# A post-norm Mamba and FFN block on one core: FFN rows turned by blocked loads and VectorE, and another order of the last tile

## The edit

The next tile's rows are no longer turned by TensorE in the FFN stage. After the row load eight more DMAs bring the same rows into the tile x1_blocks (the x1 tile of the first stage), with each run of 32 channels as a piece of 128 bytes, placed so that one VectorE transpose of 32x32 blocks gives the whole turned tile x1T in SBUF. ScalarE and VectorE make the two parts from it. The first tile is turned by TensorE as before. In the last tile channels 5 to 7 are added a half at a time, and the last two of the four normalisations go to ScalarE as scale and bias; a GpSimd product supplies the bias (VectorE gives the negated mean for it).

```diff
...
             step.wait(step.n)
             return layer_norm_tail(step, bn, mv, eps)
-        def layer_norm_tail(step, bn, mv, eps):
+        def layer_norm_tail(step, bn, mv, eps, half=0.5):
             tt, ts = nc.vector.tensor_tensor, nc.vector.tensor_scalar
             step.mark(tt(mv[:, 0, :], bn[:, :, 1], bn[:, :, 4], ALU.add))
             step.mark(tt(mv[:, 2, :], bn[:, :, 1], bn[:, :, 4], ALU.subtract))
             step.link(tt(mv[:, 1, :], bn[:, :, 2], bn[:, :, 5], ALU.add))
-            step.mark(ts(mv[:, 0, :], mv[:, 0, :], 0.5, None, ALU.mult))
+            step.mark(ts(mv[:, 0, :], mv[:, 0, :], half, None, ALU.mult))
             step.mark(tt(mv[:, 2, :], mv[:, 2, :], mv[:, 2, :], ALU.mult))
             step.link(ts(mv[:, 1, :], mv[:, 1, :], 1.0 / D, eps, ALU.mult, ALU.add))
             return nc.vector.scalar_tensor_tensor(out=mv[:, 1, :], in0=mv[:, 2, :], scalar=0.25,
...
+        SQ = 32
+        BLOCK_LOADS = 16 * KD * (P // SQ)
+        x1_blocks = x1[:].rearrange("p c n -> p (c n)").rearrange("p (k n) -> p k n", k=KD)
+        x1T = chk_xh[:, PART:].rearrange("p (k n) -> p k n", k=KD)
...
-        rsv_b = sb("rsv_b", [P, CH])
+        rsv_b, shift_b = sb("rsv_b", [P, CH]), sb("shift_b", [P, CH])
...
         with nc.Block() as block:
...
             def _(sp):
                 def load(at):
                     sp.dma_start(x1_in[:], rows(x1_dram, at)).then_inc(s_x1i, 16)
+
+                def load_blocks(at):
+
+                    flat = x1_dram.rearrange("n f -> (n f)")[bass.ds(at, TILE * D)]
+                    src = flat.rearrange("(m b k j a) -> j b k m a", b=SQ, k=KD, j=P // SQ, a=SQ)
+                    for j in range(P // SQ):
+                        for k in range(KD):
+                            dst = x1_blocks[j * SQ:(j + 1) * SQ, k, :].rearrange("b (m a) -> b m a", a=SQ)
+                            sp.dma_start(dst, src[j][:, k, :, :]).then_inc(s_blocks, 16)
                 def store(i, at):
                     sp.wait_ge(s_o, CH * i + CH)
...
                 sp.wait_ge(s_td, KD + B_DVE_BANKS)
                 sp.wait_ge(s_x1o, 16 * TILES + 1)
                 load(TILE * D)
+                load_blocks(TILE * D)
                 with sp.Fori(0, TILES - 2) as i:
                     at, at_next = sp.snap(i * (TILE * D)), sp.snap((i + 2) * (TILE * D))
                     store(i, at)
                     sp.wait_ge(s_kept, i + 2)
                     load(at_next)
+                    sp.wait_ge(s_turned, i + 1)
+                    load_blocks(at_next)
                 store(TILES - 2, (TILES - 2) * TILE * D)
                 i = TILES - 1
                 for n in range(2):
                     r = slice(2 * n, 2 * n + 2)
-                    sp.wait_ge(s_o, CH * i + 2 * n + 2)
+                    if n == 0:
+                        sp.wait_ge(s_o, CH * i + 2)
+                    else:
+                        sp.wait_ge(s_oact, 2)
                     sp.dma_start(rows(out, i * TILE * D)[:, r, :], o_sb[:, r, :]).then_inc(s_store, 16)
                 sp.wait_ge(s_store, 16 * (TILES + 1) + 1)
...
                         pe.wait_ge(s_h2, 16)
                         pe.wait_ge(s_w3, 16)
                     for j in range(KH):
-                        if more and j == TURN:
-                            turn(pe, i + 1)
                         channel(2, h2_sb, hB_hi, hB_lo, j)
                         if j >= BEHIND:
                             out_rows(j - BEHIND)
...
                         for j in range(KH - BEHIND, KH):
                             out_rows(j)
                     else:
-                        for j in range(KH - BEHIND, KH - 2):
-                            out_rows(j)
                         for half in (range(0, CH // 2), range(CH // 2, CH)):
-                            for j in range(KH - 2, KH):
+                            for j in range(KH - BEHIND, KH):
                                 out_rows(j, half)
                 pe.wait_ge(s_w[0], 16)
...
                         nc.scalar.activation(full[:, n % FULL, :], b[:], ACT.Gelu,
                                              scale=scale[:, 1 + n // KH, n % KH:n % KH + 1]).then_inc(s_gd, 1)
                         if more and n == 2 * KH + TURN - 1:
-                            turned_hi(act, i + 1)
+                            act.wait_ge(s_turned, i + 1)
+                            for k in range(KD):
+                                nc.scalar.activation(x1T_hi[:, k, :], x1T[:, k, :], ACT.Copy).then_inc(s_thi, 1)
                 with act.Fori(0, TILES - 1) as i:
                     tile(i, True)
                 tile(TILES - 1, False)
+                act.wait_ge(s_rsb, TILES + 1)
+                for c in range(CH // 2, CH):
+                    nc.scalar.activation(o_sb[:, c, :], o_sb[:, c, :], ACT.Identity, scale=rsv_b[:, c:c + 1],
+                                         bias=shift_b[:, c:c + 1]).then_inc(s_oact, 1)
             @block.gpsimd
             def _(pool):
...
                     pool.wait_ge(s_mvb, i + 1)
                     nc.gpsimd.tensor_tensor(rsv_b[:], mv_b[:, 1, :], eps[:, 3:4].broadcast_to([P, CH]),
                                             ALU.pow).then_inc(s_rsb, 1)
+                pool.wait_ge(s_rsb, TILES)
+                nc.gpsimd.tensor_tensor(shift_b[:], mv_b[:, 0, :], rsv_b[:], ALU.mult).then_inc(s_rsb, 1)
             @block.vector
             def _(dve):
...
                         nc.vector.tensor_tensor(lo, full[:, n % FULL, :], hi.bitcast(F32), ALU.subtract).then_inc(s_split, 1)
                     def gated(j):
-                        dve.wait_ge(s_ti, NBD * i + KD + j + 1)
+                        dve.wait_ge(s_ti, KH * i + KD + j + 1)
                         dve.wait_ge(s_gd, NBA * i + j + 1 + B_ACT_BANKS)
                         if j >= FULL:
                             dve.wait_ge(s_split, 3 * KH * i + j - FULL + 1)
...
                         nc.vector.tensor_copy(hi[:, n % KH, :], full[:, n % FULL, :]).then_inc(s_shi, 1)
                         dve.wait_ge(s_shi, 2 * KH * i + n - KH + 1)
                         lo(n, hi[:, n % KH, :], lo_[:, n % KH, :])
+                        if more and n == 2 * KH + TURN - 2:
+                            dve.wait_ge(s_blocks, BLOCK_LOADS * (i + 1))
+                            nc.vector.transpose(x1T.rearrange("p k n -> p (k n)"),
+                                                x1_blocks.rearrange("p k n -> p (k n)")).then_inc(s_turned, 1)
                         if more and n == 2 * KH + TURN - 1:
-                            turned_lo(dve, i + 1)
+                            for k in range(KD):
+                                dve.wait_ge(s_thi, KD * (i + 1) + k + 1)
+                                nc.vector.tensor_tensor(x1T_lo[:, k, :], x1T[:, k, :], x1T_hi[:, k, :].bitcast(F32),
+                                                        ALU.subtract).then_inc(s_td, 1)
                 def finish_last(i):
...
                     for n in range(2):
                         r = slice(2 * n, 2 * n + 2)
                         o = o_sb[:, r, :]
-                        dve.wait_ge(s_acc, KH * i + KH + 2 * n)
+                        dve.wait_ge(s_acc, KH * i + KH + BEHIND * n)
                         nc.vector.tensor_tensor(o, acc[n][:].rearrange("p (c n) -> p c n", c=2),
                                                 s3_b[:].unsqueeze(1).broadcast_to([P, 2, D]), ALU.mult).then_inc(s_accd, 1)
                         dve.wait_ge(s_accd, 2 * i + n + 2)
...
                         for c in range(2 * n, 2 * n + 2):
                             step.mark(nc.vector.bn_stats(bn_b[:, c, :], o_sb[:, c, :]))
                     step.wait(step.n)
-                    layer_norm_tail(step, bn_b, mv_b, EPS_LN).then_inc(s_mvb, 1)
+                    layer_norm_tail(step, bn_b, mv_b, EPS_LN, -0.5).then_inc(s_mvb, 1)
                     dve.wait_ge(s_rsb, i + 1)
-                    for c in range(CH):
+                    for c in range(CH // 2):
                         nc.vector.tensor_scalar(o_sb[:, c, :], o_sb[:, c, :], mv_b[:, 0, c:c + 1], rsv_b[:, c:c + 1],
-                                                ALU.subtract, ALU.mult).then_inc(s_o, 1)
+                                                ALU.add, ALU.mult).then_inc(s_o, 1)
                 def finish(i, more):
```

More of the change, by code:

```diff
@@ L1693, in post_ln_block @@
         s_kept = sem("x1_kept")
+        s_blocks = sem("x1_blocks_loaded")
+        s_turned = sem("x1_blocks_turned")
         s_gi = sem("ffn_act_item_ready")
@@ L1703, in post_ln_block @@
         s_o = sem("out_ready")
+        s_oact = sem("last_half_out_ready")
         s_store = sem("out_stored")
```

## What the kernel has to compute

```python
def ffn(x, w1_w, w1_s, w2_w, w2_s, h1_w, h1_s, h2_w, h2_s, w3_w, w3_s):
    h = silu(tlin(x, w1_w, w1_s)) * tlin(x, w2_w, w2_s)     # 256 -> 1024
    h = gelu(tlin(h, h1_w, h1_s), approximate=False)        # 1024 -> 1024
    h = gelu(tlin(h, h2_w, h2_s), approximate=False)        # 1024 -> 1024
    return tlin(h, w3_w, w3_s)                              # 1024 -> 256
# tlin(x, w, s) = einsum('bsi,oi->bso', x, w) * s, w in {-1, 0, 1} times a factor
x1 = layernorm(x + mamba_and_mlp(x))
out = layernorm(x1 + ffn(x1))
```

## The kernel as it stood

| What | Before |
|---|---|
| median of 3 runs | 1231.9 us |
| the profiled execution's own time | 1230.64 us |
| its span in the trace | 1228.8 us |
| TensorE busy in the span | 1202.0 us (98%) |
| VectorE busy | 775.3 us (63%) |
| ScalarE busy | 646.1 us (53%) |
| 1120 to 1140 us: TensorE, VectorE, ScalarE busy | 20.00, 5.76, 5.56 us |
| granted TensorE clock, whole span | 0.998 |
| load of x_in for the last tile, issued at | 1082.67 us |
| its time to landing (median of such loads) | 4.4 us |
| last two stores, to landing | 2.2 us |
| last layer's matmuls, start to start (from 1216.26 us on) | 0.12 us |

### One profiled run, no edit

One profiled execution on the slowest core, in us unless ns is written; L12 is line 12 of the kernel. 1 busy time (PEld: TensorE's weight loads), 2 busy tenths in 40 slices (PEclk: granted clock), 3 DMA queues, 4 the chain that ended last, 5 costly groups with the idle time before them and its releaser, 6 DMA issues.

```text
span 1228.8 us, 19228 instructions
## 1 busy us (share of the span) xinstructions
PE 1202.0 (98%) x6524; PEld 1012.8 (82%) x6524; DVE 775.3 (63%) x1356; ACT 646.1 (53%) x1213; POOL 232.8 (19%) x210
## 2 busy tenths in 40 slices
PE   8899999999999999999999999999999999999996
PEld 6678888888888888788888888888888888888885
DVE  6798898989899898855426336254362362543633
ACT  7788888888787888666214123142241331422420
POOL 0527162534434352610000000000000000000000
PEclk9999999999999999999999999999999999999999
DMA  8221221122222221135300001001000010010000
GB/s 292 71 82 74 82 74 62 53 81 75 96 75 96 75 88 49 67 126 228 136 1 10 26 1 34 0 0 34 0 18 16 0 34 0 0 34 0 18 1 18
DMA packets 31128, 68.37 MB, mean 56 GB/s; under 512 B 3952, under 2 KB 22512, under 8 KB 29168
## 3 DMA queue, kind: packets, MB, share of 16 engines
q1 hardware_dynamic: 31088, 67.84, 15.9%
HBM read 59.43 MB, written 22.03 MB: 66 GB/s over the span
## 4 chain that ended last, share of the span: by engine, by line
issue 53%; POOL 0%; DVE 0%; POOLq 0%; DVEq 0%
POOL rsv_b L1864 0%; DVE o_sb L1934 0%; POOLq L1862 0%; DVEq L1706 0%; POOL rsv L235 0%; POOLq L441 0%
## 5 line engine op out<-in xcount | busy, mean ns | idle before, releaser
L1850 ACT ACTIVATE full<-bank,scale 128x512 f32<-128x512 f32 x128 | 88.3, 690 | 383.9 <-PE bank L1756 383.9
L1756 PE MATMUL bank<-hB_lo,h_sb 128*128 128x512 f32 x512 | 200.2, 391 | 0.0
L1756 PE MATMUL bank<-hB_hi,h_sb 128*128 128x512 f32 x512 | 199.6, 390 | 0.0
L1756 PE MATMUL bank<-hA_hi,h_sb 128*128 128x512 f32 x512 | 199.3, 389 | 0.0
L1756 PE MATMUL bank<-hA_lo,h_sb 128*128 128x512 f32 x512 | 199.2, 389 | 0.0
L1910 DVE CAST hA_hi<-full 128x512 fp32r<-128x512 f32 x64 | 27.3, 427 | 185.8 <-ACT full L1850 185.8
L1864 POOL TENSOR_TENSOR rsv_b<-mv_b,eps 128x4 f32<-128x4 f32 x8 | 10.7, 1340 | 624.3 <-DVE mv_b L187 624.3
L1756 PEld LDWEIGHTS bank<-hA_hi,h_sb 128*128 128x128 f32 x512 | 96.1, 188 | 20.1
L1756 PEld LDWEIGHTS bank<-hA_lo,h_sb 128*128 128x128 f32 x512 | 96.1, 188 | 20.1
L1756 PEld LDWEIGHTS bank<-hB_hi,h_sb 128*128 128x128 f32 x512 | 96.2, 188 | 19.2
L1756 PEld LDWEIGHTS bank<-hB_lo,h_sb 128*128 128x128 f32 x512 | 96.2, 188 | 19.1
(11 more groups left out here) (227 smaller groups left out, 2984.8 us busy)
## 6 DMA issues: line engine op xcount, KB each, us to landing
chk_xh<-w_ffn SPq DMA_DIRECT2D x16, 704.0 KB, 4.3
ffn_raw<-w_ffn SPq DMA_DIRECT2D x8, 1408.0 KB, 6.8
h_sb<-ffn_raw SPq DMA_DIRECT2D x2, 4096.0 KB, 19.0
xT<-x_t SPq DMA_DIRECT2D x8, 512.0 KB, 6.0
x_res<-x SPq DMA_DIRECT2D x8, 512.0 KB, 3.8
x_rows<-x SPq DMA_DIRECT2D x8, 512.0 KB, 3.3
x_in<-x_rows SPq DMA_DIRECT2D x8, 512.0 KB, 4.4
x_in<-x SPq DMA_DIRECT2D x7, 512.0 KB, 4.6
```

The lines of the kernel that those rows point to most:

```text
L1756: ins = pe.matmul(o, a_, b_, start=first and n == 0, stop=last and n == 1, skip_group_check=True)
L1850: nc.scalar.activation(full[:, n % FULL, :], b[:], ACT.Gelu, scale=scale[:, 1 + n // KH, n % KH:n % KH + 1]).then_inc(s_gd, 1)
```

## A guess before measuring

TensorE, busy 20.00 of 20 us, was taken to bound the FFN stage. The terms summed as 1231.9 - 6.2 - 0.15 - 0.2 = 1225.4 us, with a range of 1224.3 to 1227.3 us.

## Measured

Run time stayed within half a per cent, down by 0.48%.

The changed kernel takes 1225.82 us, the median of 12 runs (1224.46 to 1230.44), against 1232.04 us for the kernel before in 12 runs of the same comparison: 6.2 us less, a ratio of 0.9952 with a 95% interval of 0.9943 to 0.9961. The profiled execution has a span of 1222.8 us, against 1228.8 us.

The account below looks back on a forecast made before the run.

Parts of the forecast that it names:

- The main cause: FFN stage: the eight transposes of each turn leave TensorE's list, 0.88 us a turn, seven turns, 6.2 us off.
- The new work is hidden: FFN stage: eight 128-byte-piece loads and one VectorE transpose per tile stay hidden, with some 39 us from load to need.
- strongest way to end slower: FFN loads: pieces land at 55 us, perhaps 2 us lost in each of seven tiles, 1239 us; 4% slower by over 0.2%.
- The order of the channels at the end: Last tile: four matmuls fewer before the first half's sums, 0.15 of 0.48 us counted because TensorE waits for channel 7.
- The split of the scaling: Last scaling: VectorE and ScalarE share four pieces, 1.15 us against 1.38 us on VectorE alone, 0.2 us off.
- the ScalarE piece: Last scaling: each of the two pieces on ScalarE takes about 0.38 us.
- The GpSimd product: Last scaling: the product ScalarE needs before its two pieces, about 0.25 us.
- the handoffs around it: Last scaling: handoffs estimated at 0.15 us, on top of 1.0 us for product and two ScalarE pieces.

## Afterwards

### Why the prediction was right in sum, and which term was mis-sized

**The main cause, as forecast: TensorE's list became shorter.** TensorE did not wait in the FFN stage (busy for 630.00 of the 630 us from 570 to 1200 us in the trace before), and a tile spent 0.88 us on the eight 128x128 transposes that turn the next one's rows, seven times. The forecast was 7 x 0.88 = 6.2 us off. Measured, the distance between two tiles fell from 81.59 to 80.71 us, and from the first tile of the stage to the last group of eight matmuls that both kernels add in the same order it was 6.20 us less. The median fell by 6.22 us (1232.04 to 1225.82). With the turning changed alone the ratio to the kernel before was 0.9942 (0.992 to 0.9965), with the end changed alone 0.999 (0.9979 to 1.0002). Doing every transpose twice in the kernel before cost 0.87 us more a tile, so it is the transposes that are paid for; going over to them and back takes 0.09 of the 0.88 us. The forecast took this from the distance between two Gelus, with and without a turn between them; the durations of the rows would have said something else, because a transpose is shown with 273 ns and matmuls overlap: eight of them would make 2.2 us. The Trainium skill ("TensorE: Matmul & The Clock Gate", Part 4: PE-mode transpose) tells of about 275 ns for a 128x128 transpose of bf16 inside one kernel. The rows here, of fp32, agree as a duration, with 273 ns, but a transpose holds up the next one by only 0.11 us when they stand back to back.

**The new work is hidden, as forecast.** Put into the kernel before without taking anything out, the 56 loads (eight for each of seven tiles, in pieces of 128 bytes) and the 7 VectorE transposes gave a ratio of 0.9999 (0.9989 to 1.0009) and left the tile period at 81.59 us. The forecast's strongest way to end slower was that the 128-byte pieces land late, at 55 us instead of under 39. They landed 3.1 us after their issue (the median of 56 loads of 64 KB), the eight of a tile within about 9 us of the first one's issue, with some 30 us to spare. The Trainium skill ("DMA: Bandwidth & Descriptors", Specifications) asks for transfers of at least 512 bytes for full line rate. These runs do not compare 128-byte with larger pieces; they show that a load off the path may break the rule at no cost.

**The order of the channels at the end: the size as forecast, the working not given.** In the last tile the changed kernel adds four matmuls fewer ahead of VectorE's first sum, 0.48 us. The forecast counted 0.15 us of it, since channel 7 is not split before TensorE wants it, and did not say how the rest is lost. In the trace TensorE stood still for 0.22 us in front of channel 7 and the step behind its first matmul was 0.10 us longer than usual, which leaves 0.16 us; channel 7's late split alone would have left more, so that 0.15 us was in part luck. VectorE's first sum came 0.15 us earlier behind the group of eight (2.99 against 3.14 us). It reaches the end: from that group to the end of the span the three traces with the new order take 13.36 to 13.40 us, the four with the old one 13.54 to 13.56 us.

**The split of the scaling was mis-sized.** The last two of the four normalised pieces of 128 rows went from VectorE to ScalarE, behind a GpSimd product. The forecast priced it as 1.15 against 1.38 us, 0.2 us off; it took 1.37 us, and with all four pieces back on VectorE the stretch from the GpSimd power to the end of the second store's issue was only 0.03 us longer (2.83 against 2.80 us), the end of the span no later. The term that failed is the ScalarE piece. It was priced at 0.38 us, from a row of ScalarE with the same shape but read from PSUM and without a scale and a bias for each partition. The pieces here took 0.59 us each and 1.09 us together, where 0.76 was counted. The GpSimd product was shorter than forecast, 0.20 us, and so were the handoffs around it, 0.04 us each, against 0.15 us for both. A closer row was in the trace before (group of ScalarE by line and form: busy us, mean ns of one, idle before), SBUF to SBUF with a scale for each partition, 0.50 us:

```profile
L1125 ACT ACTIVATE w_out_hi<-x,norm_w_sb 128x256 fp32r<-128x256 f32 x4 | 1.7, 498 | 0.0
```

The same view of the changed kernel has the pieces themselves:

```profile
L1880 ACT ACTIVATE o_sb<-o_sb,shift_b,rsv_b 128x256 f32<-128x256 f32 x2 | 1.1, 593 | 8.7 <-POOL shift_b L1891 8.7
```

**Why the sum still fits.** The main term is 6.2 of the 6.55 us that the forecast took off, so a term of 0.2 us that came to nothing hardly shows. From the first tile of the FFN stage to the end of the span the changed kernel's trace is 6.34 us shorter (6.20 us and 0.14 us at the end): about the forecast's sum less the 0.2 us of the split. The forecast was 1225.4 us and the time 1225.82 us; besides the 0.2 us, the kernel before was 0.14 us slower in the comparison than in the runs that the forecast started from. What is left is less than the spread of the runs, and no experiment tells it apart.

### What to carry to other kernels

Where one engine never waits, price an instruction that leaves it by the distance between two later events with and without it, not by the duration of its row. Work moved to engines that are idle for two thirds of the time can be free if its deadline lies far behind its start, as here with some 30 us to spare: check the slack, then the shape. Eight transposes here would have been 2.2 us by their rows and were 0.88 us by that distance. Before an operation is split over two engines at the end of a kernel, take the price of each piece from a row with the same operands, source memory and scale included, and add the chain of the extra product; here two pieces on ScalarE and its bias took as long as four on VectorE.

### What the runs showed of the hardware

The runs of one kernel spread by several microseconds (1224.46 to 1230.44 us for the changed one; its slowest run has no trace). In the seven traces, one of each kernel, most of such a spread lies ahead of the FFN stage, where the program is the same: the stage begins between 566.40 and 569.74 us, yet kernels with the same work in it have tile periods that agree to 0.01 us. The three traces in which it begins last, from 568.79 us on, had a granted TensorE clock of 0.97 over the first 100 us; the other four, up to 567.81 us, had 1.00 there. Part of this can be seen at shorter stretches. Busy time by stretch of 10 us (TensorE, weight loads, VectorE, ScalarE, GpSimd, then granted clock, DMA share and GB/s) shows the stretch from 10 to 20 us of the kernel with the turning alone changed:

```profile
10.00:20.00 10.00, 9.02 (x58) 8.01 (x57) 7.69 (x18) 7.33 (x15) 0.00 (x0) 0.85 0.88 291
```

Its granted clock was 0.85 there and 0.87 between 30 and 40 us, against 1.00 in both stretches of the kernel before. TensorE's timeline of that kernel shows the same matmuls slower for about 3.5 us:

```profile
17.41 0.63 PE L547 MATMUL bank<-xnT_hi,w_in_lo 128*128 128x512 f32 x1
17.83 0.63 PE L548 MATMUL bank<-xnT_lo,w_in_hi 128*128 128x512 f32 x1
...
21.11 0.39 PE L548 MATMUL bank<-xnT_lo,w_in_hi 128*128 128x512 f32 x1
21.34 0.39 PE L549 MATMUL bank<-xnT_hi,w_in_hi 128*128 128x512 f32 x1
```

A matmul of 512 columns starts every 0.42 us there and every 0.23 us a little later: the lower and the higher of the clock's two levels, 1.2 and 2.4 GHz. Ahead of the fall TensorE had been idle for 0.53 and then 0.45 us between its rows; in the kernel before it was idle for 0.28 us before the same group, and the steps stayed at 0.23 us. What makes the clock fall in one execution and not in another was not tried; with so few traces it stays open.
